# Windowed attention and a 3x3 convolution on one core: v per 7x7 patch on two 64-wide column tiles

## The chip, the cores and the metric

The kernel runs on one core of a Trainium2 chip. The metric is the device time of one execution in microseconds (us); where runs are compared, it is the median of several. The engines are PE (TensorE: matmuls, its weight loads shown as PEld), ACT (ScalarE), DVE (VectorE), POOL (GpSimd) and SP (SyncE, which issues the DMAs). Each runs its own list of instructions in order, and they meet through semaphores.

## The reference

The input x has 32 images of 56x56 pixels and 128 channels. Two residual steps are computed:

```python
x = x + _L0_conv_ref(_gn(x), qkv_weight, qkv_bias, proj_weight, proj_bias, rel_pos_table)
x = x + _L1_conv_ref(_gn(x), w, pruning_mask)
```

`_gn` is a group norm over 32 groups of 4 channels. `_L0_conv_ref` is shifted-window attention: the image is rolled by 3 and cut into 8 rows of 8 patches of 7x7 pixels (49 tokens). For each patch, q, k and v come from one linear map, and 8 heads of 16 channels attend within the patch, with a relative position bias and, at the image's edge, a mask. A projection follows, and the roll is undone. `_L1_conv_ref` is a 3x3 convolution from 128 to 128 channels. The part that changes is v:

```python
qkv = x @ qkv_weight.T + qkv_bias
q, k, v = qkv[0], qkv[1], qkv[2]          # per patch: 8 heads, 49 tokens, 16 channels
attn = softmax(einsum('whnd,whmd->whnm', q * hd ** -0.5, k) + rpb + mask)
x = einsum('whnm,whmd->whnd', attn, v)
```

## The kernel before

**Loops and units.** Every engine runs `body(i)` for each image i, written out, with a loop over 32 units u. A unit is one pair of heads for one row of patches: `r, pair = divmod(u, 4)`. So an image has 8 rows of 4 units. The attention of image i, the convolution of image i - 1 and the load and first norm of image i + 1 run side by side. The order of the work is written by hand: constants such as `LAG_T`, `VALUES_AT`, `PROJ_AT`, `G1_JOBS` and `NORM1_AT` say in which unit each step stands.

**One unit on PE** (L1002 to L1020). In even units come the scores of two units (L889). Then follow a first part of the convolution, the transposes of the probabilities of two units back (L900, `turn_probs`), the jobs marked MID, a second part of the convolution, one qkv job, a third part of the convolution and the jobs marked END. In units 1, 5, ..., 29 the values of the row before come last (`values`, L904 to L919: L913 multiplies v with the turned probabilities, L917 forms the sums of the softmax). Jobs share one bank, `misc_ps`: loaded input turned (`tin`), output turned (`tout`), the projection (`proj`, L965, at the END of units 9, 13, ... and so of units 1 and 5 of the next image), and the small matmuls of the two norms (`gn1` in units 21 and 22, `gn2` in units 6 and 7, L972). The convolution has 7 tiles of four units each, from unit 12 of an image to unit 7 of the next.

**The qkv jobs** (`qkv`, L922 to L948). Job j = u % 4 works for the row after the current one and writes the one bank `qkv_ps`. Job 0 forms q, job 1 forms k, jobs 2 and 3 form v. All products are sums of three float16 matmuls (high times high, low times high, high times low; `three`, L873 to L877, whose line L876 all of them carry). For v the tokens are the weights that are loaded, and the weight matrix (128 columns) streams. Tokens lie in `tok_hi` and `tok_lo` with 64 columns a patch (`ODD` = 64, 49 of them used). v is needed twice over: even heads on partitions 0 to 48, odd heads on partitions 64 to 112. So a load of 128 columns that starts at patch w gives patch w on the lower half and patch w + 1 on the upper half. Job 2 does this for patches 0 to 3, and job 3 for 4, 5 and 6, and then patch 7 for the lower half alone and patch 0 for the upper half alone: two matmuls of 64 loaded columns on two column tiles of the array.

**ACT empties qkv_ps** (L534 to L557). For q and k it scales and adds the bias (L543, L546). For v, job 2 is two copies and job 3 three (L555), each of one half's heads into `v`, which has room for both and zeros between. `qkv_ready` counts jobs that PE has finished, and `qkv_free` those that ACT has emptied; PE's next job waits for `qkv_free`.

**What else stands around it.** In each unit ACT first forms an exponent (`exp_unit`, L490), then copies the turned probabilities (L497, `probsT`), then the MID jobs' copies, the qkv bank, the END jobs' copies, the float16 high parts of tokens (L565) and of convolution planes (L575). DVE adds the bias (L747), forms the maximum (L752), subtracts the low parts, adds the projection to x (L790), and takes the convolution's sums (L768 to L829) and the norms' statistics. POOL subtracts the maximum (L435), runs the norms' Newton steps (L419 to L424), normalizes (L451, L474) and forms the planes (L462).

Of the kernel before, what the change touches and what calls it, by code (L numbers as in the profile page):

```python
# [39 lines left out]
IMGS, H, W, C = 32, 56, 56, 128  # L40
WIN, SHIFT, HEADS = 7, 3, 8
N = WIN * WIN
HD = C // HEADS
# [5 lines left out]
ODD = 64  # L49
QP = ODD + N  # L50
RT = WIN * W
PT_SLOTS = 6
OUT_SLOTS = 2
SUM_COLS = 2 * N
SUM_PARTS = NWIN // 2
# [34 lines left out]
def live(i, shift=0):  # L90

    return not isinstance(i, int) or 0 <= i + shift < IMGS
# [70 lines left out]
def build_block(nc, x, wqkv, bqkv, wproj, bproj, table, wconv, prune, ident_d, group_d, parity_d, mask_d, out):  # L163
    with ExitStack() as ctx:
# [317 lines left out]
        def _(act):  # L482
# [35 lines left out]
            def body(i):  # L518
                for u in range(UNITS):
# [14 lines left out]
                        evacuate_probsT(i, i * UNITS + (u - LAG_T), u - LAG_T)  # L534
                    misc(i, u, MID)
                    r, j = divmod(u, PAIRS)
                    if live(i, 0 if r < ROWS - 1 else 1):

                        number, slot = (i * ROWS + (r + 1)) * 4 + j, (r + 1) % 2
                        act.wait_ge(qkv_ready, number + 1)  # L540
                        tokens = qkv_ps[:, 0:RT].rearrange("p (w n) -> p w n", n=N)
                        if j == 0:
                            last = nc.scalar.activation(q[:, slot], tokens, ACT.Identity, bias=q_bias[:], scale=q_scale[:])  # L543
                        elif j == 1:
                            for e in range(2):
                                last = nc.scalar.activation(k[:, slot, :, e, :], tokens, ACT.Identity,  # L546
                                                            bias=k_bias[:, e:e + 1], scale=k_scale[:, e:e + 1])
                        else:

                            parts = ([(0, 4, 0, 0), (0, 4, 1, 1)] if j == 2 else  # L550
                                     [(0, 4, 4, 0), (0, 3, 5, 1), (3, 1, 0, 1)])
                            vals = qkv_ps[:].rearrange("p (w a e d) -> p w a e d", w=NWIN // 2, e=2, d=HD)
                            for b, n, w0, e in parts:
                                half = slice(ODD * e, ODD * e + ODD)
                                last = nc.scalar.copy(v[half, slot, w0:w0 + n, :, e * HD:(e + 1) * HD],  # L555
                                                      vals[half, b:b + n, :, e, :])
                        last.then_inc(qkv_free, 1)  # L557
                    misc(i, u, END)
                    row = u - HI_AT
                    if 0 <= row < ROWS and live(i, 1):  # L560

                        act.wait_ge(gn1.applied, (i + 1) * ROWS + row + 1)

                        need(act, qkv_ready, (i * ROWS + row + 1) * 4)
                        nc.scalar.copy(  # L565
                            tok_hi[:, row * NWIN:(row + 1) * NWIN, 0:N].rearrange("p w (r c) -> p w r c", c=WIN),
                            x_n[:, 1 + row * WIN:1 + (row + 1) * WIN, :].rearrange("p r (w c) -> p w r c", c=WIN))\
                            .then_inc(tok_hi_ready, 1)
# [286 lines left out]
        def _(pe):  # L855
# [23 lines left out]
            def scores(i, u):  # L879


                g, (r, pair) = i * UNITS + u, divmod(u, PAIRS)
                if pair == 0:
                    pe.wait_ge(qkv_free, (i * ROWS + r) * 4 + 2)
                need(pe, biased, g)
                for w in range(NWIN):
                    for n in range(2):
                        p0, at = ODD * (w % 2), slice((pair + n) * 32, (pair + n) * 32 + 32)
                        last = mm(scores_ps[p0:p0 + N, (u + n) % 2, (w // 2) * 2 * N:(w // 2 + 1) * 2 * N],  # L889
                                  q[at, r % 2, w, :], k[at, r % 2, w].rearrange("p e m -> p (e m)"),  # L890
                                  start=True, stop=True)
                        if w == NWIN - 1:
                            last.then_inc(scores_ready, 1)
# [10 lines left out]
            def values(row):  # L904
# [1 line left out]
                if row == 0:  # L906
                    pe.wait_ge(head_consts, 1 + 2 * PAIRS)
                pe.wait_ge(probsT_sb, (row + 1) * PAIRS)
                pe.wait_ge(qkv_free, (row + 1) * 4)
                need(pe, o_ready, row)  # L910
                for w, pair in product(range(NWIN), range(PAIRS)):
                    parts = slice(2 * HD * pair, 2 * HD * (pair + 1))
# [9 lines left out]
            def qkv(i, u):  # L922

                r, j = divmod(u, PAIRS)
                row = (r + 1) % ROWS
                number = (i * ROWS + (r + 1)) * 4 + j
                need(pe, qkv_free, number)
                if j == 0:

# [5 lines left out]
                                 ((wT_hi[:, j, :], hi), (wT_hi[:, j, :], lo), (wT_lo[:, j, :], hi)))  # L935
                else:

                    runs = [(b * C, slice(0, 128), (j - 2) * 4 + b) for b in range(4)]  # L940
                    if j == 3:
                        runs[3:] = [(3 * C, slice(0, ODD), NWIN - 1), (3 * C, slice(ODD, 128), 0)]
                    for col, parts, w in runs:
                        at, width = (row * NWIN + w) * ODD, parts.stop - parts.start
                        hi, lo = (t[:].rearrange("p w n -> p (w n)")[:, at:at + width] for t in (tok_hi, tok_lo))
                        last = three(qkv_ps[parts, col:col + C],
                                     ((hi, wT_hi[:, 2, :]), (lo, wT_hi[:, 2, :]), (hi, wT_lo[:, 2, :])))
                last.then_inc(qkv_ready, 1)  # L948

            def misc(i, u, kind, t):  # L950
# [51 lines left out]
            def body(i):  # L1002
                for u in range(UNITS):
# [6 lines left out]
                        misc(i, u, *job)  # L1010
                    conv(i, u, 1)

                    if live(i, 0 if u // PAIRS < ROWS - 1 else 1):
                        qkv(i, u)
                    conv(i, u, 2)
                    for job in misc_at(i, u, (END,)):
# [58 lines left out]
```

## Time and profile before

| what | value |
| --- | --- |
| median of 3 runs | 3521.54 us (3518.08 to 3521.81) |
| the profiled execution's own time | 3518.06 us |
| its span, first to last instruction | 3516.3 us |
| PE busy | 3193.4 us (91%), 64139 matmuls |
| DVE busy | 2897.2 us (82%) |
| ACT busy | 2448.0 us (70%) |
| POOL busy | 2302.2 us (65%) |
| mean granted clock of TensorE | 0.988 |
| v copies on ACT (L555) | 1280 |

Busy time is the union of an engine's instructions. A matmul's row lasts longer than the time after which the next one may start, since matmuls are pipelined, so starts, not durations, give PE's pace. A matmul in float32 shows as two rows. The form `128*64 128x128` reads: 128 rows and 64 columns of weights, and a moving operand of 128 partitions with 128 columns. In the timeline "x2" joins neighbouring instructions of one kind: their first start and their common length. PEclk is the granted share of the 2.4 GHz clock. An image's round takes 105 to 106.5 us in the steady part.

### The profile page before, as it was taken

How to read it: one execution, taken by the hardware profiler on the slowest of the kernel's cores; microseconds unless marked ns; L12 is line 12 of the kernel's file. 1: busy time of each engine (PE TensorE's matmuls, PEld its weight loads, DVE VectorE, ACT ScalarE, POOL GpSimd, SP SyncE). 2: the span in 40 equal slices, each digit the busy share in tenths (PEclk: the TensorE clock that was granted, in tenths of full speed). 3: DMA queues.
4: the chain of work that ended last, by engine and by line, in shares of the span. 5: the costliest groups of instructions: out<-in, count | busy, mean ns of one | idle time of the engine just before them, and what ended most of it. 6: DMA issues, size and time to landing. Idle time of an engine off the chain costs nothing.

```text
span 3516.3 us, 154043 instructions
## 1 busy us (share of the span) xinstructions
PE 3193.4 (91%) x64139; PEld 2678.4 (76%) x64139; DVE 2897.2 (82%) x6143; ACT 2448.0 (70%) x5473; POOL 2302.2 (65%) x3683
## 2 busy tenths in 40 slices
PE   2899999999999999999999999999999999999996
PEld 1678778778778777778777778778777778777785
DVE  5688888888888888888888888888888888888885
ACT  1777777767767767767777777777767777667772
POOL 4476666766666766666766666766667766667763
PEclk9999999999999999999999999999999999999998
DMA  2112111222111222211222111222112222112111
GB/s 59 37 45 53 48 42 47 51 50 52 49 40 48 52 50 52 49 41 48 50 51 53 45 45 48 50 50 53 45 41 52 50 51 53 44 41 50 33 36 35
DMA packets 352643, 165.99 MB, mean 47 GB/s; under 512 B 148048, under 2 KB 351952, under 8 KB 351952
## 3 DMA queue, kind: packets, MB, share of 16 engines
q1 hardware_dynamic: 351952, 156.13, 18.2%
q8 instruction: 512, 8.39, 1.0%
q14 instruction: 179, 1.47, 0.1%
HBM read 53.31 MB, written 51.38 MB: 30 GB/s over the span
## 4 chain that ended last, share of the span: by engine, by line
PE 45%; DVE 21%; POOL 18%; issue 11%; ACT 2%; SPq 1%; DMA 1%; DVEq 0%; POOLq 0%; ACTq 0%
PE conv_ps L994 11%; PE qkv_ps L876 8%; PE scores_ps L889 7%; POOL s_sb L435 6%; PE attn_ps L913 5%; DVE s_sb L747 5%; PE probsT_ps L900 5%; PE attn_ps L917 4%; POOL plane L462 4%; PE misc_ps L965 3%; DVE plane_lo L759 3%; DVE s_max L752 2%; POOL x_n L451 2%; PE misc_ps L956 1%; POOL gn_t L419 1%
## 5 line engine op out<-in xcount | busy, mean ns | idle before, releaser
L435 POOL TENSOR_TENSOR s_sb<-s_sb,s_max 113x392 f32<-113x392 f32 x1024 | 959.9, 937 | 1037.2 <-DVE s_max L752 1036.4
L497 ACT COPY probsT<-probsT_ps 128x392 f32<-128x392 f32 x1024 | 489.4, 478 | 343.3 <-PE probsT_ps L900 332.9
L490 ACT ACTIVATE probs<-s_sb 113x392 f32<-113x392 f32 x1024 | 552.5, 540 | 230.9 <-POOL s_sb L435 228.2
L462 POOL TENSOR_TENSOR plane<-x_n 128x224 f32<-128x224 f32 x896 | 639.7, 734 | 18.7
L900 PE MATMUL probsT_ps<-ident,probs 113*128 113x113 f32 x4096 | 583.6, 264 | 38.0 <-ACT probsT L497 38.0
L752 DVE TENSOR_REDUCE s_max<-s_sb 113x8 f32<-113x392 f32 x1024 | 574.5, 561 | 35.3
L747 DVE TENSOR_TENSOR s_sb<-scores_ps,bias 113x392 f32<-113x392 f32 x1024 | 567.7, 554 | 14.6 <-PE scores_ps L889 7.6
L555 ACT COPY v<-qkv_ps 64x256 f32<-64x256 f32 (+2 forms) x1280 | 390.1, 324 | 207.2 <-PE qkv_ps L876 201.1
L994 PE MATMUL conv_ps<-plane_hi,wc_hi 128*128 128x224 f16 x2688 | 482.2, 262 | 25.0 <-DVE conv_y L821 21.2
L900 PEld LDWEIGHTS probsT_ps<-ident,probs 113*128 113x128 f32 x4096 | 430.8, 141 | 92.5 <-ACT probs L490 51.4
L994 PE MATMUL conv_ps<-plane_hi,wc_lo 128*128 128x224 f16 x2688 | 477.9, 260 | 0.0
L889 PE MATMUL scores_ps<-k,q 32*49 32x98 f32 x16384 | 458.9, 248 | 0.9 <-issue 0.9
L913 PEld LDWEIGHTS attn_ps<-probsT,v 128*32 128x32 f32 x16384 | 209.6, 114 | 298.2 <-ACT probsT L497 244.7
L994 PE MATMUL conv_ps<-plane_lo,wc_hi 128*128 128x224 f16 x2688 | 408.7, 261 | 1.2 <-DVE plane_lo L759 0.9
L889 PEld LDWEIGHTS scores_ps<-k,q 32*49 32x49 f32 x16384 | 353.7, 119 | 65.1 <-issue 7.1
L876 PE MATMUL qkv_ps<-wT_hi,tok_hi 128*128 128x128 f16 (+1 forms) x2304 | 393.4, 225 | 3.7 <-ACT v L555 2.1
L876 PE MATMUL qkv_ps<-wT_lo,tok_hi 128*128 128x128 f16 (+1 forms) x2304 | 387.0, 220 | 0.0
L876 PE MATMUL qkv_ps<-wT_hi,tok_lo 128*128 128x128 f16 (+1 forms) x2304 | 386.8, 220 | 0.0
L913 PE MATMUL attn_ps<-probsT,v 128*32 128x49 f32 x16384 | 245.7, 214 | 146.2 <-ACT probsT L497 143.9
L732 DVE RECIPROCAL recip<-attn_ps 128x98 f32<-128x98 f32 x256 | 196.2, 766 | 196.3 <-PE attn_ps L917 196.1
L790 DVE SCALAR_TENSOR_TENSOR x<-misc_ps,w_max,x 128x371 f32<-128x371 f32 (+2 forms) x576 | 199.7, 393 | 178.2 <-PE misc_ps L965 177.8
L474 POOL TENSOR_SCALAR x_n<-x,gn_y,gn_shift 128x371 f32<-128x371 f32 (+2 forms) x576 | 333.9, 590 | 7.6 <-POOL gn_shift L424 7.6
(138 smaller groups left out, 6546.8 us busy)
## 6 DMA issues: line engine op xcount, KB each, us to landing
x_in<-in_x_dram SPq DMA_DIRECT2D x224, 224.0 KB, 3.2
recip_wide<-recip SPq DMA_DIRECT2D x1024, 49.0 KB
out_dram<-x_out SPq DMA_DIRECT2D x224, 224.0 KB, 2.3
x<-in_L_conv_w_dram SPq DMA_DIRECT2D x1, 576.0 KB
x<-L_conv_pruning_mask_dram SPq DMA_DIRECT2D x1, 576.0 KB
x_n<-_conv_rel_pos_table_dram SPq DMA_DIRECT2D x14, 10.7 KB
x_n<-in_mask_dram SPq DMA_DIRECT2D x1, 196.0 KB
plane<-n_L_conv_qkv_weight_dram SPq DMA_DIRECT2D x1, 192.0 KB
```

The costliest lines, as they stand in the source:

```text
L435: nc.gpsimd.tensor_tensor(s, s, top, ALU.subtract).then_inc(sub_ready, 1)
L462: last = nc.gpsimd.tensor_tensor(plane[:, t % 2, j], *sums[j])
L490: nc.scalar.activation(probs[0:QP, slot % 2, :, :, 0:N], s_sb[0:QP, slot % 4], ACT.Exp)\
L497: nc.scalar.copy(probsT[:, g % PT_SLOTS], probsT_ps[:].rearrange("p (w n) -> p w n", n=ODD)[:, :, 0:N])\
L555: last = nc.scalar.copy(v[half, slot, w0:w0 + n, :, e * HD:(e + 1) * HD], vals[half, b:b + n, :, e, :])
L747: vec.tensor_tensor(s_sb[0:QP, u % 4].rearrange("p w h m -> p (w h m)"), scores_ps[0:QP, u % 2, 0:WP * 2 * N], bias[0:QP, edge, u % PAIRS] ...
L752: vec.tensor_reduce(s_max[0:QP, u % 4], s_sb[0:QP, u % 4].rearrange("p w h m -> p (w h) m"), AX.X, ALU.max).then_inc(max_ready, 1)
L876: last = mm(out_ps, w, t, start=(n == 0), stop=(n == 2))
L889: last = mm(scores_ps[p0:p0 + N, (u + n) % 2, (w // 2) * 2 * N:(w // 2 + 1) * 2 * N], q[at, r % 2, w, :], k[at, r % 2, w].rearrange("p e m ...
L900: last = nc.tensor.transpose(probsT_ps[:, w * 128:w * 128 + QP], probs[0:QP, u % 2, w].rearrange("p e m -> p (e m)"), ident[0:QP, 0:QP])
L913: mm(attn_ps[parts, w * N:(w + 1) * N], v[:, row % 2, w, pair, :], probsT[:, (row * PAIRS + pair) % PT_SLOTS, w, :], start=True, stop=True)
L994: last = mm(conv_ps[:, j, 0:PP].rearrange("p (r w) -> p r w", w=W), w[:, j * KW + dx, :], p[:, j, k * TPAIRS:(k + 1) * TPAIRS, dx:dx + W], ...
```

## The change

v becomes one job a row instead of two. For each of the 8 patches the 64 token columns are loaded as weights twice, into the lower and into the upper column tile of the array, and only the 64 weight columns of the even heads (lower) or of the odd heads (upper) stream past. Each patch and each half so gets a stretch of 64 columns of `qkv_ps`, and 8 patches fill all 512. That is 48 matmuls in place of 27. ACT empties the bank with two copies of 64 partitions x 512 in place of five smaller ones. `QKV_JOBS` = 3 replaces 4 in all counts of `qkv_ready` and `qkv_free`, and the fourth unit of a row has no qkv job on PE or ACT.

```diff
+QKV_JOBS = 3
...
                     r, j = divmod(u, PAIRS)
-                    if live(i, 0 if r < ROWS - 1 else 1):
+                    if j < QKV_JOBS and live(i, 0 if r < ROWS - 1 else 1):
-                        number, slot = (i * ROWS + (r + 1)) * 4 + j, (r + 1) % 2
+                        number, slot = (i * ROWS + (r + 1)) * QKV_JOBS + j, (r + 1) % 2
                         act.wait_ge(qkv_ready, number + 1)
...
-                            parts = ([(0, 4, 0, 0), (0, 4, 1, 1)] if j == 2 else
-                                     [(0, 4, 4, 0), (0, 3, 5, 1), (3, 1, 0, 1)])
-                            vals = qkv_ps[:].rearrange("p (w a e d) -> p w a e d", w=NWIN // 2, e=2, d=HD)
-                            for b, n, w0, e in parts:
+                            vals = qkv_ps[:].rearrange("p (w a d) -> p w a d", w=NWIN, d=HD)
+                            for e in range(2):
                                 half = slice(ODD * e, ODD * e + ODD)
-                                last = nc.scalar.copy(v[half, slot, w0:w0 + n, :, e * HD:(e + 1) * HD],
-                                                      vals[half, b:b + n, :, e, :])
+                                last = nc.scalar.copy(v[half, slot, :, :, e * HD:(e + 1) * HD], vals[half])
...
-                    runs = [(b * C, slice(0, 128), (j - 2) * 4 + b) for b in range(4)]
-                    if j == 3:
-                        runs[3:] = [(3 * C, slice(0, ODD), NWIN - 1), (3 * C, slice(ODD, 128), 0)]
-                    for col, parts, w in runs:
-                        at, width = (row * NWIN + w) * ODD, parts.stop - parts.start
-                        hi, lo = (t[:].rearrange("p w n -> p (w n)")[:, at:at + width] for t in (tok_hi, tok_lo))
-                        last = three(qkv_ps[parts, col:col + C],
-                                     ((hi, wT_hi[:, 2, :]), (lo, wT_hi[:, 2, :]), (hi, wT_lo[:, 2, :])))
+                    w_hi, w_lo = (t[:, 2, :].rearrange("p (a e d) -> p a e d", e=2, d=HD) for t in (wT_hi, wT_lo))
+                    for w in range(NWIN):
+                        hi, lo = (t[:, row * NWIN + w, :] for t in (tok_hi, tok_lo))
+                        for n, (tokens, weights) in enumerate(((hi, w_hi), (lo, w_hi), (hi, w_lo))):
+                            for e in range(2):
+                                half = slice(ODD * e, ODD * e + ODD)
+                                last = mm(qkv_ps[half, w * ODD:(w + 1) * ODD], tokens, weights[:, :, e, :],
+                                          start=(n == 0), stop=(n == 2))
                 last.then_inc(qkv_ready, 1)
...
-                    if live(i, 0 if u // PAIRS < ROWS - 1 else 1):
+                    if u % PAIRS < QKV_JOBS and live(i, 0 if u // PAIRS < ROWS - 1 else 1):
                         qkv(i, u)
```

The first place where the order of PE's instructions moves is the end of the v job of unit 22, ahead of a norm's small matmul. In the rows, `wT_hi` and `wT_lo` are the weights' high and low parts, `tok_hi` and `tok_lo` those of the tokens, and a pair such as 64x64 is loaded columns by streamed columns. Before:

```order
L876 MATMUL qkv_ps<-wT_hi,tok_hi 128x128
L876 MATMUL qkv_ps<-wT_hi,tok_lo 128x128
L876 MATMUL qkv_ps<-wT_lo,tok_hi 128x128
L994 MATMUL conv_ps<-plane_hi,wc_lo 128x224 x2
L972 MATMUL misc_ps<-gn_var,group 128x2 [waits gn1_var_ready,misc_free]
```

And in the changed kernel, at the same place:

```order
L942 MATMUL qkv_ps<-wT_hi,tok_hi 64x64 x2
L942 MATMUL qkv_ps<-wT_hi,tok_lo 64x64 x2
L942 MATMUL qkv_ps<-wT_lo,tok_hi 64x64 x2
L990 MATMUL conv_ps<-plane_hi,wc_lo 128x224 x2
L968 MATMUL misc_ps<-gn_var,group 128x2 [waits gn1_var_ready,misc_free]
```

The three rows are one patch: before, each patch has three matmuls at full width; now it has six, in pairs on two column tiles, and the job holds all eight patches before the convolution and the norm's matmul follow.

The second place is on PE the end of unit 23 and the scores of unit 24. Before:

```order
L994 MATMUL conv_ps<-plane_lo,wc_hi 128x224 x3
L876 MATMUL qkv_ps<-wT_hi,tok_hi 128x128 [waits qkv_free]
L876 MATMUL qkv_ps<-wT_hi,tok_lo 128x128
L876 MATMUL qkv_ps<-wT_lo,tok_hi 128x128
L876 MATMUL qkv_ps<-wT_hi,tok_hi 128x128
L876 MATMUL qkv_ps<-wT_hi,tok_lo 128x128
```

In the changed kernel:

```order
L898 MATMUL probsT_ps<-ident,probs 128x113 x3
L990 MATMUL conv_ps<-plane_hi,wc_lo 128x224 x3
L990 MATMUL conv_ps<-plane_lo,wc_hi 128x224 x3
L887 MATMUL scores_ps<-k,q 49x98 [waits biased,qkv_free]
L887 MATMUL scores_ps<-k,q 49x98 x15
```

The second v job with its 15 matmuls is gone, and the scores follow the convolution directly.

## Rows read from the trace of the kernel before

**Rows 1.** Page, part 1: busy time, share, instructions of each engine.

```profile
PE 3193.4 (91%) x64139; PEld 2678.4 (76%) x64139; DVE 2897.2 (82%) x6143; ACT 2448.0 (70%) x5473; POOL 2302.2 (65%) x3683
```

**Rows 2.** Windows, one image's round: stretch and length; busy us per engine; PEclk, DMA.

```profile
1736.00:1773.10 37.10, 37.05 (x739) 31.90 (x733) 29.86 (x59) 27.65 (x63) 18.96 (x27) 0.97 0.16 37
1773.10:1785.81 12.71, 11.03 (x238) 8.90 (x237) 11.70 (x34) 7.11 (x18) 3.25 (x7) 1.00 0.16 38
1785.81:1798.83 13.02, 11.24 (x237) 8.94 (x237) 9.11 (x17) 9.34 (x22) 12.11 (x24) 1.00 0.21 53
1798.83:1814.39 15.56, 15.56 (x371) 13.50 (x374) 13.35 (x28) 13.69 (x31) 14.25 (x19) 1.00 0.35 90
1814.39:1841.99 27.60, 23.91 (x414) 20.01 (x410) 25.04 (x55) 17.93 (x41) 21.88 (x38) 1.00 0.17 42
```

The busy times stand in the order PE, PEld, DVE, ACT, POOL.

**Rows 3.** Windows within the second, third and fifth of these stretches.

```profile
1773.10:1783.98 10.88, 10.29 (x236) 8.78 (x236) 9.94 (x30) 6.15 (x15) 1.69 (x3) 1.00 0.11 23
1783.98:1799.03 15.05, 12.18 (x256) 9.25 (x258) 11.03 (x22) 10.50 (x24) 13.86 (x29) 1.00 0.23 61
1814.39:1838.92 24.53, 23.73 (x414) 20.01 (x410) 23.71 (x52) 16.44 (x37) 19.05 (x33) 1.00 0.19 47
```

**Rows 4.** Timeline of PE, v in units 14 and 15: start, length, line, operation.

```profile
1802.35 0.22 PE L876 MATMUL qkv_ps<-wT_hi,tok_hi 128*128 128x128 f16 x1
...
1803.02 0.26 PE L994 MATMUL conv_ps<-plane_hi,wc_lo 128*128 128x224 f16 x1
...
1805.60 0.22 PE L876 MATMUL qkv_ps<-wT_hi,tok_hi 128*128 128x128 f16 x1
...
1806.05 0.22 PE L876 MATMUL qkv_ps<-wT_lo,tok_hi 128*128 128x128 f16 x1
1806.19 0.25 PE L876 MATMUL qkv_ps<-wT_hi,tok_hi 128*64 128x128 f16 x2
1806.27 0.23 PE L876 MATMUL qkv_ps<-wT_hi,tok_lo 128*64 128x128 f16 x2
1806.33 0.23 PE L876 MATMUL qkv_ps<-wT_lo,tok_hi 128*64 128x128 f16 x2
1806.49 0.29 PE L889 MATMUL scores_ps<-k,q 32*49 32x98 f32 x2
```

**Rows 5.** Timeline of PE's weight loads in the same tile form.

```profile
1806.19 0.12 PEld L876 LDWEIGHTS qkv_ps<-wT_hi,tok_hi 128*64 128x64 f16 x2
1806.22 0.12 PEld L876 LDWEIGHTS qkv_ps<-wT_hi,tok_lo 128*64 128x64 f16 x2
```

**Rows 6.** Timeline of PE, values of unit 17 and the sums behind them.

```profile
1812.71 0.93 PE L913 MATMUL attn_ps<-probsT,v 128*32 128x49 f32 x64
1813.46 0.35 PE L917 MATMUL attn_ps<-probsT,head_ones 128*32 128x98 f32 x8
```

**Rows 7.** Groups by form on ACT: count, busy us, mean ns, idle before and releaser.

```profile
L555 ACT COPY v<-qkv_ps 64x256 f32<-64x256 f32 x768 | 281.2, 366 | 204.2 <-PE qkv_ps L876 201.1
L514 ACT COPY x_out<-misc_ps 112x512 f32<-112x512 f32 x224 | 130.9, 584 | 42.1 <-PE misc_ps L962 33.1
```

**Rows 8.** Timeline, DVE at unit 17's projection, PE and DVE at unit 22's norm.

```profile
1812.82 0.75 DVE L790 SCALAR_TENSOR_TENSOR x<-misc_ps,w_max,x 128x371 f32<-128x371 f32 x2 [0.74 <-PE misc_ps L965]
...
1830.81 0.30 PE L972 MATMUL misc_ps<-gn_var,group 128*128 128x2 f32 x2
1830.88 0.38 DVE L768 TENSOR_TENSOR m_sum<-m,conv_ps 128x224 f32<-128x224 f32 x1
1831.18 0.15 DVE L716 TENSOR_SCALAR gn_ve<-misc_ps 128x1 f32<-128x1 f32 x1
```

**Rows 9.** Timeline of PE, values of unit 25 in two images, with the wait ahead.

```profile
1735.29 1.54 PE L913 MATMUL attn_ps<-probsT,v 128*32 128x49 f32 x64 [2.92 <-ACT probsT L497]
...
1842.02 0.92 PE L913 MATMUL attn_ps<-probsT,v 128*32 128x49 f32 x64 [2.92 <-ACT probsT L497]
```

**Rows 10.** Windows, the stretch behind the first of these waits.

```profile
1735.00:1738.30 3.30, 3.01 (x104) 2.73 (x108) 0.10 (x1) 2.60 (x6) 2.11 (x4) 0.50 0.02 5
```

More of the change, by code:

```diff
@@ L562, in body @@
                         act.wait_ge(gn1.applied, (i + 1) * ROWS + row + 1)
-                        need(act, qkv_ready, (i * ROWS + row + 1) * 4)
+                        need(act, qkv_ready, (i * ROWS + row + 1) * QKV_JOBS)
                         nc.scalar.copy(
@@ L883, in scores @@
                 if pair == 0:
-                    pe.wait_ge(qkv_free, (i * ROWS + r) * 4 + 2)
+                    pe.wait_ge(qkv_free, (i * ROWS + r) * QKV_JOBS + 2)
                 need(pe, biased, g)
@@ L908, in values @@
                 pe.wait_ge(probsT_sb, (row + 1) * PAIRS)
-                pe.wait_ge(qkv_free, (row + 1) * 4)
+                pe.wait_ge(qkv_free, (row + 1) * QKV_JOBS)
                 need(pe, o_ready, row)
@@ L925, in qkv @@
                 row = (r + 1) % ROWS
-                number = (i * ROWS + (r + 1)) * 4 + j
+                number = (i * ROWS + (r + 1)) * QKV_JOBS + j
                 need(pe, qkv_free, number)
```

## The prediction

> **What bounds the kernel now.** I began with the page's busy shares: PE leads with 91%, DVE follows with 82% [rows 1]. PE's figure includes the tails of pipelined matmuls, so I next cut one image's round (105.99 us) into five stretches where the binding engine changes and read the busy times by window [rows 2]. They show two regimes. In the first stretch (values of unit 25 to the projection of unit 5 of the next image) PE is busy 37.05 of 37.10 us, and in the fourth (values of unit 13 to the sums of unit 17) 15.56 of 15.56: there PE's own work sets the time. In the second, third and fifth PE stands still for 1.68, 1.78 and 3.69 us. Within those, the finer windows [rows 3] show DVE busy 9.94 of 10.88 us up to the maximum of unit 8, POOL 13.86 of 15.05 behind it, and DVE 23.71 of 24.53 from unit 18 to unit 24. A PE that finishes earlier there only waits longer.
>
> A row has its v work in units 2 and 3 (mod 4). Of the eight rows of an image, three lie in the first stretch (units 26, 30 and 2) and one in the fourth (unit 14). The other four (6, 10, 18, 22) lie where DVE or POOL binds. So the change is priced for four rows of eight.
>
> **v on PE, before.** In the timeline of one row [rows 4] the first v job runs from 1802.35 to 1803.02: 12 full-width matmuls, 0.056 us each, 0.67 us. The second runs from 1805.60 to the scores at 1806.49, 0.89 us. It holds nine more such matmuls, then a change to 64-wide column tiles: 0.14 us from the last full matmul to the first tiled one, of which 0.056 is the matmul's own stream, so the change costs 0.09. The change on to the scores costs the same (1806.33 to 1806.49). Together 1.56 us a row.
>
> **v on PE, after.** 8 patches times 3 terms are 24 steps, each a load and a matmul on both tiles, 64 columns streamed instead of 128. Rows 4 already hold this tile form: each row marked x2 is one step on both tiles side by side, 0.25 us for two against 0.22 for one. Its first step takes 0.08, the second 0.06: the first waits about 0.02 for its weights, the second finds them loaded. The load rows [rows 5] say the same: a second load goes out 0.03 after the first, while the first matmul streams. Half the columns stream in 0.028. No row has a step that short, so I bound it: 0.028 from below (the stream), 0.056 from above (a step as long as today's). I take 0.031, the 0.03 between loads with a little for the handover, since the weight tile is of the very form of rows 5. Issue does not bind: the values group sends 64 loads and 64 matmuls from 1812.71 to 1813.46 [rows 6], 0.0059 us an instruction; 96 in 0.744 us need 0.0078.
>
> Unit 2 then costs 0.09 in, 0.02 first weights, 24 x 0.031 = 0.74, 0.09 out: 0.94, which is **0.27 more** than now. Unit 3 keeps one change of tiling, 0.09 from conv to scores, and loses 0.80. Net **0.53 us a row**; four rows: 2.10 us an image.
>
> On this price the Trainium skill speaks against the change. "TensorE: Matmul & The Clock Gate", section "LDWEIGHTS (loading the stationary operand)", gives a load P columns / 1.2 ns, here 53 ns for 64; "TensorEngine Tiling (Array Packing)", section "Restrictions", adds that column tiling has no fast weight load. By these a step would be about 0.053 (an estimate from the first page) and a row would save nothing. The 0.03 between two loads of this form in this case's trace [rows 5] disagrees, and I go by it.
>
> **v on ACT.** Five copies a row become two of 64x512. Three of the five have 64x256 and take 0.366 each; a 128x512 copy takes 0.584 [rows 7], so the two come to about 1.17. ACT has slack in both PE-bound stretches (27.65 busy of 37.10, 13.69 of 15.56), so I cost this at nothing. What could break the cover: in unit 2 ACT now copies 1.17 instead of 0.73 us and starts 0.27 later, which pushes the following exponent by 0.71; the empty unit 3 gives that back. The qkv bank is free for the next q job a whole unit earlier, worth nothing, since PE hardly waits for it.
>
> **What the later unit 2 delays.** Behind v in units 6 and 22 PE issues the small matmuls of the two norms. In unit 22 the matmul's row ends at 1831.11 and DVE takes its result at 1831.18, straight behind its previous instruction [rows 8]; unit 6 looks alike. DVE binds there, so 0.27 later less at most 0.07 of slack is 0.20 to 0.27 lost, and I take 0.23 twice: **0.46 us an image**. The tile load behind v in units 10, 14, 18 has DVE slack and costs nothing.
>
> **The clock.** At unit 25 PE waits 2.92 us for ACT's probsT, behind POOL's norm. After 16 of the 31 waits of this kind the granted clock fell: the values group takes 1.54 us in one image and 0.92 in another after the same wait [rows 9], and the stretch behind has PEclk 0.50 (the 1.2 GHz level) with 3.01 us of PE work [rows 10], half of it, 1.5 us, lost. PE will now reach unit 25 0.53 earlier and its release will come 0.23 later: the wait grows to about 3.7 us, and I expect the fall after some 27 of 31. Eleven more times 1.5 us over 31 images: **0.53 us an image**.
>
> **Sum.** 2.10 - 0.46 - 0.53 = 1.11 us an image, 32 images: 36 us, from the profiled execution's 3518 us to 3482. The median of the three runs is 3.5 above that execution, so 3485. As a formula with step s: gain per image 5.57 - 144 s. It vanishes at s = 0.039.
>
> DVE has room for it: it waits 0.74 for the projection of unit 17 [rows 8], more than the 0.53 that PE gains ahead of it.
>
> **Rivals.**
> 1. *The load sets the step* (slower). If a load on a tile does not run under a matmul as short as itself, a step stays at 0.056: 5.57 - 8.06 = -2.49 us an image, 80 us, 3601. It decides from s = 0.039. For it: no row shows a stream as short as a load. Against: rows 5. By the skill's 53 ns the formula gives -2.1 an image and about 3588. Chance 0.13.
> 2. *All rows count.* If the waits of stretches two, three and five move with PE, because their chains also start from PE's work, eight rows of 0.53 over 32 images give 135 us, 3387. For it: PE's 91% [rows 1]. Against: rows 3. Chance 0.07.
> 3. *Nothing comes out.* The step is near 0.039, or another engine takes up the gain in the PE-bound stretches (DVE busy 29.86 of 37.10 in the first, 13.35 of 15.56 in the fourth). 3521 give or take 7. Chance 0.11.
>
> **The numbers.** The forecast has 0.69. Its own range: with s = 0.028, no further fall of the clock and no norm delay, 4 x (1.27 - 24 x 0.028) = 2.4 us an image, 3445; with s = 0.036 and a fall after every wait, 0.2 an image, 3515. Eight times in ten: 3428 to 3524, which leaves out rivals 1 and 2 (0.20 together) and takes in the third; the 17 below 3445 are for the order in which POOL and DVE meet. A measurement of this kernel tells 0.2%, 7 us, from no change. Faster: 0.69 and 0.07, 0.76; same 0.11; slower 0.13.
>
> **What would show it.** Right: v matmuls of 128*64 with 64 columns start about 0.03 apart in pairs, v takes 0.9 to 1.0 us in unit 2, conv is followed by scores in unit 3; ACT's v copies take 0.58; the wait at unit 25 is 3.5 to 3.9 us, more of the values groups behind it take over 1.5 us, and the projection-to-projection time falls in units 14, 26, 30 and 2 alone. Wrong: steps of 0.05 or more, or a lower span in the windows where DVE and POOL bind.

## The result, and the profile after

The changed kernel takes 3594.84 us (median of 4 runs, 3590.51 to 3602.06) against 3519.83 us for the kernel before (4 runs, the three of the table ahead among them): ratio 1.0217, 95% interval 1.0205 to 1.0230. It is **slower by 75 us**; 3485 was forecast, and the range ended at 3524. The profiled execution took 3602.06 us, with a span of 3600.3 us and a mean granted clock of 0.960, where before it was 0.988. The granted clock has two levels here, 0.50 and 1.00, so the time at the lower one is 2 x (1 - 0.960) x 3600.3 = 288 us, against 84 before. "Time at half clock" below is worked out in this way.

The page's busy times, which answer to [rows 1], and the group of ACT's v copies [rows 7]:

```profile
PE 3192.0 (89%) x69515; PEld 2580.9 (72%) x69515; DVE 2904.7 (81%) x6143; ACT 2348.0 (65%) x4705; POOL 2286.1 (63%) x3683
L554 ACT COPY v<-qkv_ps 64x512 f32<-64x512 f32 x512 | 296.9, 580 | 157.4 <-PE qkv_ps L942 152.7
```

PE's busy time has hardly changed, though v is shorter: at half clock the same work takes longer. The five stretches of one round [rows 2] stand here for the round that ends with the values of unit 25 of image 20, and behind them two short windows of the same round; columns as in [rows 2].

```profile
2210.43:2248.37 37.94, 37.35 (x780) 30.78 (x772) 29.99 (x59) 25.90 (x53) 18.24 (x27) 0.91 0.16 37
2248.37:2260.72 12.35, 10.55 (x258) 8.20 (x257) 11.58 (x34) 7.23 (x16) 3.25 (x7) 1.00 0.16 38
2260.72:2274.52 13.80, 12.13 (x258) 9.61 (x258) 8.53 (x15) 9.77 (x20) 12.88 (x25) 0.88 0.20 51
2274.52:2290.58 16.06, 15.51 (x393) 12.81 (x396) 14.12 (x29) 12.69 (x27) 13.33 (x18) 1.00 0.33 87
2290.58:2318.45 27.87, 23.35 (x456) 18.67 (x452) 25.10 (x55) 17.00 (x35) 21.93 (x38) 1.00 0.17 42
2210.71:2217.54 6.83, 6.83 (x127) 5.53 (x117) 4.28 (x7) 2.98 (x8) 3.56 (x6) 0.50 0.18 34
2268.73:2272.14 3.41, 3.41 (x19) 2.63 (x17) 2.73 (x6) 2.36 (x6) 3.33 (x5) 0.50 0.01 3
```

The first stretch has 0.91 of the clock: behind the wait of unit 25 the granted clock is 0.50 for 6.83 us, twice as long as behind the same wait before [rows 10]. The third has 0.88, where before it was 1.00: a fall inside unit 12 that the kernel before does not have. By the granted clock over the whole run, a fall in unit 12 comes in 29 of the 32 images (before: none), and one behind unit 25 in 26 of 31 (before: 16), 18 of them at the double length. And the fourth stretch, forecast to lose 0.53 us, is 16.06 where it was 15.56, at full clock.

TensorE's timeline in that image, where the clock falls: the values of unit 25 and the transposes of unit 12, each with the wait ahead in brackets.

```profile
2209.72 0.47 PE L911 MATMUL attn_ps<-probsT,v 128*32 128x49 f32 x24 [3.00 <-ACT probsT L498]
...
2268.16 0.58 PE L898 MATMUL probsT_ps<-ident,probs 113*128 113x113 f32 x4 [1.50 <-ACT probsT L498]
```

The half-clock windows begin 0.99 and 0.57 us behind these starts. TensorE had stood still for 3.00 us in unit 25 (before 2.92 [rows 9]), and for 1.50 in unit 12. Before, the wait in unit 12 was 0.56. ACT's copy of turned probabilities, for which it waits, stands behind the v copies of unit 10: 0.74 us before, 1.17 after. Between the two ACT has no gap after, and one of 0.23 us before. First TensorE's and ACT's rows of before, then ACT's row after:

```profile
2216.71 0.58 PE L900 MATMUL probsT_ps<-ident,probs 113*128 113x113 f32 x4 [0.56 <-ACT probsT L497]
2213.55 0.74 ACT L555 COPY v<-qkv_ps 64x256 f32<-64x256 f32 x2
```

```profile
2265.01 1.17 ACT L554 COPY v<-qkv_ps 64x512 f32<-64x512 f32 x2
```

What a fall costs can be read inside one trace, by comparing images with and without it (images 1 to 29). Before, the stretch from the values of unit 25 to the projection of unit 5 takes 35.61 us without and 36.90 with a fall. In the changed kernel it takes 35.19 without, 36.73 with one of 3.41 us and 37.86 with one of 6.83. The stretch from the values of unit 9 to those of unit 13 there takes 13.03 us without (two images) and 13.90 with a fall in unit 12.

TensorE's timeline of v in unit 14 and of units 14 to 17 behind it, which answers to [rows 4]:

```profile
2277.96 0.26 PE L990 MATMUL conv_ps<-plane_hi,wc_lo 128*128 128x224 f16 x1
2278.14 0.22 PE L942 MATMUL qkv_ps<-wT_hi,tok_hi 128*64 128x64 f16 x2
2278.20 0.20 PE L942 MATMUL qkv_ps<-wT_hi,tok_lo 128*64 128x64 f16 x2
2278.23 0.20 PE L942 MATMUL qkv_ps<-wT_lo,tok_hi 128*64 128x64 f16 x2
...
2278.89 0.20 PE L942 MATMUL qkv_ps<-wT_lo,tok_hi 128*64 128x64 f16 x2
2279.03 0.37 PE L990 MATMUL conv_ps<-plane_hi,wc_lo 128*128 128x224 f16 x2
2279.23 0.55 PE L952 MATMUL misc_ps<-ident,x_in 112*128 112x112 f32 x4
...
2280.92 0.60 PE L952 MATMUL misc_ps<-ident,x_in 112*128 112x112 f32 x4 [0.16 <-ACT x L507]
...
2281.65 0.45 PE L990 MATMUL conv_ps<-plane_lo,wc_hi 128*128 128x224 f16 x3
2282.03 0.89 PE L887 MATMUL scores_ps<-k,q 32*49 32x98 f32 x32
...
2288.05 0.93 PE L961 MATMUL misc_ps<-o_sb,w_proj 128*128 128x392 f32 x2 [0.39 <-ACT x L507]
```

From 2278.20 to 2278.89 there are 22 steps, of 0.0314 us each. From the first v matmul to the convolution is 0.89 us (before 0.67), and 0.09 more goes ahead of it for the change of tiling. Unit 15 has the convolution followed by the scores after 0.38 us. But two jobs on `misc_ps` now wait for ACT's x copy.

Behind that stands this chain on ACT and DVE (their timelines, same stretch):

```profile
2279.14 1.17 ACT L554 COPY v<-qkv_ps 64x512 f32<-64x512 f32 x2 [0.54 <-PE qkv_ps L942]
2280.33 0.53 ACT L507 COPY x<-misc_ps 128x448 f32<-128x448 f32 x1
...
2280.51 1.15 DVE L771 BATCH_NORM_STATS2 gn_stats<-x 128x6 f32<-128x448 f32 x2
2282.14 0.39 DVE L815 TENSOR_TENSOR m_diff<-m,conv_ps 128x224 f32<-128x224 f32 x1 [0.48 <-PE conv_ps L990]
2282.44 0.38 DVE L816 TENSOR_TENSOR conv_y<-conv_ps,m_sum 128x224 f32<-128x224 f32 x1
2282.74 0.38 DVE L819 TENSOR_TENSOR conv_y<-m_diff,conv_ps 128x224 f32<-128x224 f32 x1
2283.16 0.69 DVE L827 SCALAR_TENSOR_TENSOR result<-conv_y,wc_scale,x 128x448 f32<-128x448 f32 x1
```

The x copy of unit 14 stands behind two v copies (1.17 us). TensorE's transposes of unit 15 wait for it, so the convolution's last part is late, and DVE, which has no gap here in the kernel before (its `m_diff` row is shown under the experiments), stands still for 0.48 us.

Groups by line over the whole run (count; busy us, mean ns; idle us ahead and who ended it), before and then after:

```profile
L817 DVE TENSOR_TENSOR m_diff<-m,conv_ps 128x224 f32<-128x224 f32 x224 | 83.6, 373 | 30.7 <-PE conv_ps L994 28.8 <-DVE gn_y L720 0.8
L716 DVE TENSOR_SCALAR gn_ve<-misc_ps 128x1 f32<-128x1 f32 x64 | 9.6, 150 | 1.8 <-PE misc_ps L972 1.8
L697 DVE COPY gn_mean<-misc_ps 128x1 f32<-128x1 f32 x64 | 9.5, 148 | 1.0 <-PE misc_ps L972 1.0
```

```profile
L815 DVE TENSOR_TENSOR m_diff<-m,conv_ps 128x224 f32<-128x224 f32 x224 | 84.7, 378 | 95.6 <-PE conv_ps L990 92.5 <-DVE gn_y L718 0.8
L714 DVE TENSOR_SCALAR gn_ve<-misc_ps 128x1 f32<-128x1 f32 x64 | 9.8, 154 | 9.4 <-PE misc_ps L968 9.4
L695 DVE COPY gn_mean<-misc_ps 128x1 f32<-128x1 f32 x64 | 9.7, 152 | 8.3 <-PE misc_ps L968 5.9
```

DVE's wait for the convolution is 65 us longer in all, those for the two norms 15 us.

### The profile page after: what moved, and what is told of

Same layout as the page of the kernel before. It is cut to its first block, busy times and chain, and to the rows that moved or that the text cites. A ratio compares the mean times of both kernels' runs of the same rounds, so it can differ in the third digit from the quotient of the medians.

```text
span 3600.3 us, 164027 instructions
## 1 busy us (share of the span) xinstructions
PE 3192.0 (89%) x69515; PEld 2580.9 (72%) x69515; DVE 2904.7 (81%) x6143; ACT 2348.0 (65%) x4705; POOL 2286.1 (63%) x3683
## 4 chain that ended last, share of the span: by engine, by line
PE 46%; DVE 21%; POOL 13%; issue 12%; ACT 5%; DMA 1%; SPq 1%; ACTq 0%; DVEq 0%; POOLq 0%
PE conv_ps L990 11%; PE scores_ps L887 6%; POOL s_sb L436 6%; PE attn_ps L911 6%; PE qkv_ps L942 5%; PE probsT_ps L898 5%; PE attn_ps L915 5%; DVE s_sb L745 4%; DVE s_max L750 4%; PE misc_ps L961 3%; PE qkv_ps L874 2%; ACT probsT L498 2%; DVE plane_lo L757 2%; DVE o_sb L735 2%; DVE conv_y L819 2%
## 5 line engine op out<-in xcount | busy, mean ns | idle before, releaser
L898 PE MATMUL probsT_ps<-ident,probs 113*128 113x113 f32 x4096 | 597.8, 269 | 72.9 <-ACT probsT L498 66.6
L898 PEld LDWEIGHTS probsT_ps<-ident,probs 113*128 113x128 f32 x4096 | 448.2, 145 | 129.4 <-ACT probs L491 62.5
L990 PE MATMUL conv_ps<-plane_hi,wc_hi 128*128 128x224 f16 x2688 | 501.5, 270 | 43.3 <-DVE conv_y L819 38.8
L990 PE MATMUL conv_ps<-plane_hi,wc_lo 128*128 128x224 f16 x2688 | 495.3, 268 | 0.1
L887 PE MATMUL scores_ps<-k,q 32*49 32x98 f32 x16384 | 477.6, 254 | 4.8 <-issue 3.0
L887 PEld LDWEIGHTS scores_ps<-k,q 32*49 32x49 f32 x16384 | 368.6, 123 | 94.9 <-issue 55.9
L554 ACT COPY v<-qkv_ps 64x512 f32<-64x512 f32 x512 | 296.9, 580 | 157.4 <-PE qkv_ps L942 152.7
L990 PEld LDWEIGHTS conv_ps<-plane_hi,wc_hi 128*128 128x128 f16 x2688 | 246.1, 101 | 112.5 <-DVE conv_y L819 53.3
L547 ACT ACTIVATE k<-qkv_ps,k_bias,k_scale 128x392 f32<-128x392 f32 x512 | 322.4, 686 | 2.2 <-PE qkv_ps L874 2.1
L757 DVE TENSOR_TENSOR plane_lo<-plane,plane_hi 128x448 f16<-128x448 f32 x448 | 307.2, 686 | 11.3 <-ACT plane_hi L573 10.7
```

Source lines behind the costliest of these rows:

```text
L757: vec.tensor_tensor(plane_lo[:, two, at, 1:W + 1], plane[:, t % 2, two], plane_hi[:, two, at, 1:W + 1], ALU.subtract).then_inc(plane_lo_re ...
L898: last = nc.tensor.transpose(probsT_ps[:, w * 128:w * 128 + QP], probs[0:QP, u % 2, w].rearrange("p e m -> p (e m)"), ident[0:QP, 0:QP])
L990: last = mm(conv_ps[:, j, 0:PP].rearrange("p (r w) -> p r w", w=W), w[:, j * KW + dx, :], p[:, j, k * TPAIRS:(k + 1) * TPAIRS, dx:dx + W], ...
```

## The experiments

Two questions: what the clock costs, and what remains once it is held. In the results "before" is the kernel before, run beside it (medians of 3517.6 to 3518.8 us). Where a few us matter, runs are compared by their ratios to it.

**The clock: idle matmuls in the waits.** TensorE multiplies into a bank that is free at that time, and nothing reads the result. Both edits on the changed kernel (r1), one of them (r3, r4), and the first on the kernel before (r2):

```diff
+            def fill(out, count):
+                for n in range(count):
+                    mm(out, wT_hi[:, 0, :], flat(wT_hi), start=True, stop=True)
...
+                if row % ROWS == 5:
+                    need(pe, o_ready, row)
+                    fill(attn_ps[:, 0:3 * C], 12)
                 pe.wait_ge(probsT_sb, (row + 1) * PAIRS)
...
+                    if u == 12 and live(i) and live(i, 1):
+                        need(pe, misc_free, misc_number(i, "tin", 1))
+                        fill(misc_ps[:, 0:3 * C], 7)
```

> The changed kernel with idle matmuls put into two PE waits: 12 of 384 columns (about 0.16 us each, 1.9 us) ahead of the wait for probsT in unit 25, 7 (1.1 us) ahead of the transposes in unit 12; their results are overwritten unread. Clock theory (the changed kernel's half-clock stretches, 292 us against 84 us before, are what it lost): the mean granted clock comes back to 0.98 or more and the time falls to 3470 to 3510. Rival, waits (later v copies on ACT and later norm matmuls hold up PE): the clock may come back, the time stays at 3580 or more.

> The kernel before with the same 12 idle matmuls ahead of the wait in unit 25. Clock theory: the 16 falls behind that wait vanish, 16 x 1.5 us = 24 us less, about 3497. Waits: no change, 3520.

> The changed kernel with the idle matmuls of unit 25 alone. Clock theory: about 164 of the 292 us at half clock go, the 30 falls in unit 12 stay; 3525 to 3550. Waits: 3580 or more.

> The changed kernel with the idle matmuls of unit 12 alone. Clock theory: the 30 falls in unit 12 (102 us at half clock) go and those behind unit 25 stay; 3545 to 3570. Waits: 3580 or more.

Measured: r1 3521.51 us (ratio to before 1.0008, 0.9999 to 1.0018), clock 0.995; r2 3504.54 (0.996, 0.9945 to 0.9975), 0.997; r3 3530.04 (1.0034, 1.0021 to 1.0047), 0.994; r4 3542.77 (1.0071, 1.0045 to 1.0098), 0.984. The times that the clock theory gave came in r3 alone: r1 is 12 us above its range, r2 8 us above its 3497, r4 2 us below its range. Idle matmuls give the changed kernel 73 us and the kernel before 14. So 59 of the 75 us are clock. The comparison of images with and without falls, above, gives about the same: some 84 us in the changed kernel and 21 before (an estimate: the falls of each kind times what one costs), 63 in the difference. The two places hang together. With unit 25 alone filled (r3), the falls in unit 12 drop from 29 to 8, though the waits there are as long as before (1.44 to 1.52 us); with unit 12 alone filled (r4), those behind unit 25 drop from 26 to 12, at the same 3.00 us. So the length of the wait alone doesn't decide whether the clock falls, and the gains of the two places (65 us in r3, 52 in r4) do not add. What links them was not tested. But with the clock held on both sides the change still costs 17 us, where some 52 were to be gained (the 36 forecast, and the 0.53 an image taken off for the clock).

**What remains.** I took ACT's two copies in a row for the cause (theory A) and TensorE's longer job (J) for its rival. All four have both sets of idle matmuls. r5 empties the odd heads in unit 3:

```diff
...
-                            for e in range(2):
-                                half = slice(ODD * e, ODD * e + ODD)
-                                last = nc.scalar.copy(v[half, slot, :, :, e * HD:(e + 1) * HD], vals[half])
+                            e = j - 2
+                            half = slice(ODD * e, ODD * e + ODD)
+                            last = nc.scalar.copy(v[half, slot, :, :, e * HD:(e + 1) * HD], vals[half])
-                        last.then_inc(qkv_free, 1)
+                        if j != 2:
+                            last.then_inc(qkv_free, 1)
```

> The changed kernel with both sets of idle matmuls (3521.5 us in their own run), and ScalarE alone is altered: it empties the even heads' tile in unit 2 of a row and the odd heads' tile in unit 3, so that its next x copy and exponent stand behind one copy of 0.58 us, not two; TensorE's program is that of the changed kernel. Theory A (with the clock held, what is left to explain, 3521.5 against 3504.5 us, comes from ScalarE's two copies in a row, which hold back the x copy and so the buffer of the transposes): 3506 us or less, and the stretch from the values of unit 13 to those of unit 17 falls from 14.39 us to 13.9 or below. Theory J (it comes from TensorE's job itself, 0.27 us longer in unit 2, with all that TensorE issues behind it there): 3516 to 3524 us, the stretch still at 14.3 to 14.4. Theory S (TensorE's time in these rows is not what the stretches wait for, so no placement gives anything back): within 4 us of 3521.

r6 has v in two jobs, patches 0 to 3 in unit 2, 4 to 7 in unit 3:

```diff
+QKV_JOBS = 4
...
+                            wins = slice((j - 2) * 4, (j - 2) * 4 + 4)
                             for e in range(2):
-                                last = nc.scalar.copy(v[half, slot, :, :, e * HD:(e + 1) * HD], vals[half])
+                                last = nc.scalar.copy(v[half, slot, wins, :, e * HD:(e + 1) * HD], vals[half, wins])
...
-                    for w in range(NWIN):
+                    for w in range((j - 2) * 4, (j - 2) * 4 + 4):
```

> The changed kernel with both sets of idle matmuls, and v again in two jobs: patches 0 to 3 in unit 2, patches 4 to 7 in unit 3, both on the column tiles, emptied by two copies of 64x256 each. The column tiles stay, the one job of 512 columns goes. Theory A: ScalarE's copies are again spread over two units (0.73 us in each), so 3506 us or less. Theory J: TensorE's unit 2 is now shorter than in the kernel before by some 0.26 us and unit 3 too, so nothing behind it is late: 3480 to 3500 us. Theory S: the kernel before with its idle matmuls took 3504.5, and this takes 3500 to 3510.

r7 has the one job in unit 3 (`if u % PAIRS != 2`, its number and ACT's place to match):

> The changed kernel with both sets of idle matmuls, and the one job of v moved from unit 2 of a row to unit 3, its two copies too; no transposes, norm step or projection stands behind it at that unit's end. Theory A: the x copies of units 10, 14 and 18 stand ahead of the v copies, so their buffer comes free early: 3490 to 3506 us, but the next row's q job, in unit 0, waits for the copies. Theory J: the same sign, 3485 to 3506, by units 2 of 0.66 us less and the norms no longer late. Theory S: 3504 to 3525.

r8 leaves ACT's odd copy out (`for e in range(1)`):

> The changed kernel with both sets of idle matmuls, without ScalarE's second copy of v (the odd heads' half of v is not emptied): ScalarE has 0.58 us a row less in unit 2. Theory A: 3500 us or less, more than the odd copy's move to unit 3 gives. Theory J and theory S: 3514 to 3522 us, since ScalarE is not what is waited for.

Measured: r5 3514.00 us (0.9992, 0.9982 to 1.0001), r6 **3485.68** (0.9905, 0.9888 to 0.9921), r7 3494.72 (0.9936, 0.9921 to 0.9951), r8 3513.94 (0.9988, 0.9979 to 0.9997). r5 lies between what theory A (3506 or less) and theory J (3516 to 3524) gave. As the cause of the whole rest theory A falls: taking the copy away gives no more than moving it, 7.5 us (5.6 by the ratios). Putting the job in two gives 36, moving it whole to unit 3 gives 27 (r7, where TensorE's transposes of unit 17 then wait for ACT). The means over images 3 to 29, us from the first row of one group in the trace to that of the next:

| from, to | before | r2 | after | r1 | r5 | r6 | r7 |
| --- | --- | --- | --- | --- | --- | --- | --- |
| values 25, projection 5 | 36.33 | 35.69 | 37.18 | 35.37 | 35.29 | 35.26 | 34.99 |
| projection 5, values 9 | 13.26 | 13.27 | 13.33 | 13.35 | 13.32 | 13.27 | 13.32 |
| values 9, values 13 | 13.01 | 13.04 | 13.81 | 13.10 | 13.07 | 13.01 | 13.30 |
| values 13, values 17 | 13.92 | 13.92 | 14.40 | 14.39 | 14.38 | 13.81 | 14.06 |
| values 17, values 25 | 29.31 | 29.45 | 29.71 | 29.82 | 29.70 | 29.39 | 29.34 |

From r1 to r6 the fourth row of the table gives 0.58 and the fifth 0.43 of 1.29 us an image (r1's profiled execution, 3528 us, is the slowest of its ten, so that this sum is somewhat high). In the fifth, 0.26 us is DVE's wait for the norm of unit 22, which r6 no longer has; the rest of it was not traced.

**Why the fourth stretch does not recover with ACT's copy.** In r5 the x copy is on time, yet the stretch stays at 14.38. TensorE is still 0.25 us late at the convolution's end, and there DVE runs into POOL: its `result` takes 1.07 us on the mean of images 3 to 29, where it takes 0.69 in r1 and 0.70 in r6. In r1 itself DVE waits 0.49 us for the convolution and starts ahead of POOL. r10 makes this lateness alone, in the kernel before with the idle matmuls of unit 25:

```diff
+                    if t == 3 and live(i):
+                        for n in range(2):
+                            mm(misc_ps[:, 0:336], wT_hi[:, 0, :], flat(wT_hi)[:, 0:336], start=True, stop=True)
                     for s in range(SUB):
```

> The kernel before with the idle matmuls of unit 25 (3504.5 us), and two idle matmuls of 336 columns, some 0.29 us, ahead of the transposes at the end of unit 14 alone, once an image: they make TensorE as late there as the change's one job does; nothing is written that is read. Theory V (the stretch from the values of unit 13 to those of unit 17 is set by VectorE, which works there without a gap, and being late at the convolution's end in unit 15 costs more than the lateness, since its next operation then meets GpSimd's): the stretch goes from 13.92 to 14.3 to 14.4 us, 3515 to 3520 us in all. Rival P (TensorE sets the stretch): 14.2 us, 3512 to 3514. Rival N (there is slack for 0.29 us): 13.92, 3504 to 3506.

Measured: 3518.92 us (1.0000, 0.9990 to 1.0009) against 3504.54, and 14.37 in the stretch. So some 0.29 us on TensorE costs 0.45 an image. DVE's and POOL's timelines at that place, in the kernel before and then in r10:

```profile
2229.33 0.37 DVE L817 TENSOR_TENSOR m_diff<-m,conv_ps 128x224 f32<-128x224 f32 x1
...
2230.33 0.69 DVE L829 SCALAR_TENSOR_TENSOR result<-conv_y,wc_scale,x 128x448 f32<-128x448 f32 x1
2230.45 1.08 POOL L462 TENSOR_TENSOR plane<-x_n 128x224 f32<-128x224 f32 x1
```

```profile
2229.53 0.39 DVE L817 TENSOR_TENSOR m_diff<-m,conv_ps 128x224 f32<-128x224 f32 x1
...
2230.51 0.66 POOL L462 TENSOR_TENSOR plane<-x_n 128x224 f32<-128x224 f32 x1
2230.55 1.10 DVE L829 SCALAR_TENSOR_TENSOR result<-conv_y,wc_scale,x 128x448 f32<-128x448 f32 x1
```

Before, DVE starts 0.12 us ahead of POOL and takes 0.69 us; in r10 it starts 0.04 behind and takes 1.10, and POOL's operation is shorter by as much. Theory V holds, in time and in the stretch; TensorE's lateness alone (rival P) would have given 14.2.

**The clock once more.** My reading of the clock was that the column tiles left too little work of the full array (theory C). r9 is r6 without idle matmuls, r12 has those of unit 25 alone; r11 and r13 are r1 with idle matmuls on column tiles. In r13 all go to the lower tile, as below; in r11 twice as many go to the two tiles by turns:

```diff
-                    mm(out, wT_hi[:, 0, :], flat(wT_hi), start=True, stop=True)
+                    mm(out[0:ODD], wT_hi[:, 0, 0:ODD], flat(wT_hi), start=True, stop=True)
```

> v in two jobs of four patches on the column tiles (3485.7 us with both sets of idle matmuls), here without any idle matmul. Theory C (the column tiles themselves, wherever they stand, leave so little work of the full array that the granted clock falls): 3540 to 3580 us, over 200 us of the run at half clock, with falls in unit 12 and behind the wait of unit 25 in most images. Theory W (the falls came of the one job's late units and the new waits alone): 3490 to 3510 us, at most 110 us at half clock (the kernel before has 83.5).

> The changed kernel with idle matmuls in the same two places and for the same time as in the run that took 3521.5 us, but on the two 64-wide column tiles, two at a time (twice as many matmuls of 64 weight columns, none of 128). Theory C (it is work of the full array that keeps the granted clock up, not a busy TensorE as such): over 150 us at half clock, 3560 to 3605 us. Rival B (any busy TensorE keeps it up): 3518 to 3530 us and at most 50 us at half clock.

> v in two jobs of four patches on the column tiles, with the idle matmuls of unit 25 alone. With the one job, leaving out those of unit 12 cost 8.5 us (3530.0 against 3521.5). Theory C: the same here, 3488 to 3500 us, the best with one place of idle work. Theory W (falls in unit 12 belong to the one job's waits): 3478 to 3488 us.

> The changed kernel with idle matmuls in the same two places and for the same time as in the two runs that held the clock (3521.5 us on the full array, 3516.7 on two column tiles at a time), here on one 64-wide column tile at a time, so with half of the array at work. Theory H (what counts is how much of the array works: v took two tiles at a time and for two thirds of the time, so the loss lies in the waits beside it): half the array doesn't hold the clock, over 100 us at half clock, 3545 to 3600 us. Rival B (any matmul that fills the wait holds it): at most 50 us at half clock, 3514 to 3526 us.

Measured: r9 3518.01 us (0.9998, 0.9989 to 1.0007), clock 0.981; r11 3516.65 (0.9995, 0.9985 to 1.0004), 0.996; r12 3488.46 (0.9914, 0.9899 to 0.9929), 0.995; r13 3519.00 (1.0004, 0.9994 to 1.0013), 0.997. Idle matmuls on one or two tiles did the same in these two places as those on the full array, so theory C falls for the filler. In r9 the clock falls in unit 12 in 7 images, not 29, and behind unit 25 in 22, nearly always at the single length: 134 us at half clock, between the 84 of before and the 288, and between what the two theories gave. TensorE's wait in unit 12 is 0.97 us with two jobs and 1.50 with one, so most of unit 12's falls go with the one job. With unit 25 filled, the idle matmuls of unit 12 are worth 2.8 us with two jobs (r12 against r6, within the scatter of four runs each; r12 lies at the border of its two ranges) and 8.5 with one (r3 against r1). Why two jobs still make more falls behind unit 25 than the 16 of before, though the wait is of about the same length (3.00 us for 2.92), was not settled.

## Why the prediction was wrong

**The step: right.** 0.0314 us against 0.031 taken; the first rival did not come, so that the 0.13 given to a slower kernel came true for another reason. Unit 2 became 0.31 us longer (forecast 0.27), unit 3 0.80 shorter (0.80): 0.49 a row for 0.53. The load of 53 ns (an estimate for 64 columns by the formula of the Trainium skill, "TensorE: Matmul & The Clock Gate", section "LDWEIGHTS (loading the stationary operand)") does not bound the step on these tiles; the trace disagrees at 31 ns a step, load and matmul together.

**"The clock": the term that failed most.** I priced 0.53 us an image, for eleven more falls of one kind. Measured: 59 us in all, 1.9 an image. The number of falls behind unit 25 was about right (26 for the 27 forecast), and 1.5 us for a single one is near what the trace shows (1.29 before, 1.54 after). But the wait there is 3.00 us, not the forecast 3.7, so that the number came out by luck, and 18 of the falls were of the double length, at 2.67 us each. The 29 falls in unit 12, at 0.87 each, were not foreseen, because I asked of each unit only what it loses or gains, not which waits of TensorE grow (here from 0.56 to 1.50 us, behind ACT's probsT). Why the wait of unit 25 did not grow was not shown; in r9, where no unit 2 is late, it is 3.00 too.

**"ACT has slack, so I cost this at nothing", and "the tile load behind v in units 10, 14, 18 has DVE slack and costs nothing": wrong.** Shares of a stretch (ACT 13.69 of 15.56, DVE 13.35) hid that at one point of it DVE goes from job to job without a gap. The job's 0.31 and the longer copies make DVE wait 0.48 us there, and nothing behind gives it back: the fourth stretch gained -0.48, not 0.53.

**"There PE's own work sets the time" (rows that count): wrong.** Even with the clock held and nothing late (r6 against r2) the column tiles give 0.43 us in the first stretch, where three rows were to give 1.6, and 0.11 in the fourth: 18.9 us in all, not 67. (In two jobs a row saves TensorE 0.37 us, not 0.53, since it changes the tiling once more; four rows of that would be 47 us.) TensorE was busy 37.05 of 37.10 us, but a chain as long ran beside it. It shows in both kernels from the values of unit 25 to those of unit 29. In r2 (DVE and POOL by timeline, then the values of unit 29 on TensorE):

```profile
2256.99 0.77 DVE L732 RECIPROCAL recip<-attn_ps 128x98 f32<-128x98 f32 x1 [3.20 <-PE attn_ps L925]
...
2264.78 0.56 DVE L752 TENSOR_REDUCE s_max<-s_sb 113x8 f32<-113x392 f32 x1
2265.43 1.09 POOL L435 TENSOR_TENSOR s_sb<-s_sb,s_max 113x392 f32<-113x392 f32 x1 [1.39 <-DVE s_max L752]
...
2267.51 0.61 PE L921 MATMUL attn_ps<-probsT,v 128*32 128x49 f32 x36
```

And in r6, ACT among them:

```profile
2247.40 0.77 DVE L731 RECIPROCAL recip<-attn_ps 128x98 f32<-128x98 f32 x1 [2.92 <-PE attn_ps L924]
...
2255.20 0.56 DVE L751 TENSOR_REDUCE s_max<-s_sb 113x8 f32<-113x392 f32 x1
2255.84 1.09 POOL L436 TENSOR_TENSOR s_sb<-s_sb,s_max 113x392 f32<-113x392 f32 x1 [1.39 <-DVE s_max L751]
2256.96 0.54 ACT L491 ACTIVATE probs<-s_sb 113x392 f32<-113x392 f32 x1 [1.11 <-POOL s_sb L436]
2257.92 0.60 PE L920 MATMUL attn_ps<-probsT,v 128*32 128x49 f32 x36 [0.41 <-ACT probsT L498]
```

The window of DVE's part there, DVE busy 8.19 of 8.36 us:

```profile
2247.40:2255.76 8.36, 8.36 (x167) 7.39 (x164) 8.19 (x16) 7.09 (x16) 4.89 (x7) 1.00 0.14 28
```

From DVE's reciprocal to the next values is 10.52 us in both. TensorE saved 0.37 a row in r6 and then waits 0.41. On the mean of 27 images r6 gains nothing from the values of unit 25 to those of 29 (12.20 us in both), 0.09 from there to the values of unit 1, and 0.31 from there to the projection of unit 5. So the chain is shown for the first of these parts; in the second TensorE again waits ahead of the values (0.20 us for none), and what holds it there was not traced. This is the mechanism of the third rival, "another engine takes up the gain in the PE-bound stretches", which I gave 0.11; its 3521 did not come, since the clock and the one job stand on top of it.

**The norms' delay: right as a wait.** 0.46 us an image forecast; DVE's waits for them grew by 14.9 us in all, 0.47 an image, about half at each norm. Not all of it reached the time: the second stretch, which holds the wait of 0.24 us in unit 6, is only 0.07 us longer, since DVE's waits for the projections in it are shorter by 0.96.

**The sum**, against 3518.8 for before: clock 73.3 - 14.3 = +59.0, the one job 3521.5 - 3485.7 = +35.8, the column tiles' shorter work 3485.7 - 3504.5 = -18.8: +76. It is a split of the measured difference between runs, so it must come out near the 75; it is no check. The part that helps is the smallest. With v in two jobs on the column tiles and idle matmuls in one wait (r12) or two (r6), the kernel is about 0.9% faster than before, of which idle matmuls alone give 0.4% (r2); without idle matmuls (r9) it equals it.

## What to carry to other kernels

A busy share of 100% does not say that an engine sets the time: follow the other engines from one common event to the next, and a chain without gaps there caps what the busy engine can give. Price a longer job by what stands behind it on every engine at that point, and look in the trace for a place where that lateness meets an operation of another engine. When TensorE's work is shortened, list its waits, the new and the longer ones too, and ask of each whether the clock still holds behind it; idle matmuls in the wait are a cheap trial.

## What the hardware showed that I had not expected

- 0.16 us in who starts first decides between DVE and POOL: DVE's `result` takes 0.69 us when it starts 0.12 ahead of POOL's `plane`, and 1.10 when it starts 0.04 behind. The Trainium skill says so of the pair ("SBUF — State Buffer", section "🔬 SBUF: two separate sides": a lock held for the whole instruction, the first to start gets it), and the trace agrees on who is slowed: the one that starts second, by about 0.4 us.
- A wait of TensorE of 1.44 to 1.51 us in unit 12 was followed by 3.41 us at 1.2 GHz in 28 of the images 1 to 30. With the same waits there and idle matmuls in unit 25 alone, half an image earlier (r3), it was so in 7 of them. With idle matmuls in both places the run's mean clock was 0.995 (r1), with them in unit 12 alone 0.984 (r4).
- A step of load and matmul on two 64-wide column tiles side by side takes 0.0314 us.
